# New orders in two attention stages, and the expert stage joined to the routing stage without a barrier

**Profile.** The page is one execution under the profiler, slowest core; times in us unless marked ns, Lnnn a source line. Parts: engine busy times, 40 slices in busy tenths (PEclk is TensorE's granted clock), DMA queues, the critical chain, the costliest instruction groups (busy, mean ns, idle before and its releaser), DMA issues. The chain is left out here.

```text
span 942.6 us, 26236 instructions
## 1 busy us (share of the span) xinstructions
PE 816.5 (87%) x9320; PEld 620.1 (66%) x9320; DVE 644.7 (68%) x1562; ACT 466.3 (49%) x1085; POOL 358.4 (38%) x326
## 2 busy tenths in 40 slices
PE   4799999999997999999799999999997880388882
PEld 2577777777775989988566666666666780255551
DVE  5888888888886656454577777777775458456561
ACT  2466666666664333233566666666666740023220
POOL 3455555555551410000243333444431110457763
PEclk9899999999999999999999999999999755599997
DMA  7432111111112500000001111111110498265542
GB/s 235 142 104 58 47 50 47 47 42 47 50 42 91 176 7 0 0 0 1 9 18 35 33 33 30 27 31 33 33 40 20 142 300 289 66 160 93 86 67 34
DMA packets 72603, 65.27 MB, mean 69 GB/s; under 512 B 26224, under 2 KB 67568, under 8 KB 72560
## 3 DMA queue, kind: packets, MB, share of 16 engines
q1 hardware_dynamic: 66416, 55.27, 19.2%
q0 software_dynamic: 6144, 9.44, 5.9%
HBM read 42.07 MB, written 14.22 MB: 60 GB/s over the span
## 5 line engine op out<-in xcount | busy, mean ns | idle before, releaser
L446 ACT ACTIVATE pr_t<-bank 128x512 f32<-128x512 f32 x128 | 76.5, 598 | 63.8 <-PE bank L342 63.0
L879 POOL TENSOR_TENSOR g_k_bd<-g_k_t,head_mask 128x1024 f32<-128x1024 f32 x32 | 60.6, 1893 | 123.7 <-ACT g_k_t L1058 123.7
L541 DVE TENSOR_REDUCE top<-bank 128x32 f32<-128x2048 f32 x32 | 73.3, 2292 | 31.9 <-PE bank L330 31.9
L342 PE MATMUL bank<-ident,sub 128*128 128x128 f32 x512 | 82.3, 283 | 3.2 <-ACT pr_t L446 2.2
L297 POOL TENSOR_TENSOR rot<-part_a,part_b 128x512 f32<-128x512 f32 x32 | 42.5, 1330 | 105.4 <-DVE part_b L562 105.4
L703 ACT ACTIVATE f_hid<-bank,b 128x128 f32<-128x128 f32 x128 | 36.5, 368 | 86.7 <-PE bank L649 86.7
L874 POOL TENSOR_TENSOR xres<-xres,g_out_bias 128x256 f32 (+1 forms) x32 | 23.3, 729 | 142.4 <-DVE g_xn L1082 142.4
L342 PEld LDWEIGHTS bank<-ident,sub 128*128 128x128 f32 x512 | 56.1, 141 | 31.9 <-issue 17.1
L545 DVE TENSOR_TENSOR sub<-bank,top 128x2048 f32<-128x2048 f32 x32 | 73.3, 2292 | 3.9
L312 POOL TENSOR_TENSOR k_bd<-qk_t,head_mask 128x1024 f32<-128x1024 f32 x32 | 60.6, 1893 | 19.6 <-ACT qk_t L469 19.6
L649 PE MATMUL bank<-f_xs_t,w 128*128 128x128 f32 x512 | 64.8, 281 | 0.0
(11 more groups left out here) (217 smaller groups left out, 2033.1 us busy)
## 6 DMA issues: line engine op xcount, KB each, us to landing
table<-r_row SPq DMA_DIRECT2D x16, 320.0 KB, 3.4
e_first_gu<-in_experts_in SPq DMA_DIRECT2D x6, 768.0 KB, 7.2
sums<-mixed SPq DMA_DIRECT2D x64, 64.0 KB, 1.9
parts_o<-mixed SPq DMA_DIRECT2D x64, 64.0 KB, 1.9
out<-xres SPq DMA_DIRECT2D x32, 128.0 KB, 1.7
e_w_gu<-in_experts_in SPq DMA_DIRECT2D x5, 768.0 KB, 6.1
xres<-in_x SPq DMA_DIRECT2D x2, 1152.0 KB, 10.3
e_first_d<-in_experts_out SPq DMA_DIRECT2D x6, 384.0 KB, 8.5
```

What stands on the lines that cost most here:

```text
L342: m = pe.transpose(b_pr[:, j * P:(j + 1) * P], sub[:, v, cols], k.ident[:, :])
L446: act.activation(pr_t[:, e, :, :].rearrange("p j q -> p (j q)"), b_pr[:, :], ACT.Exp).then_inc(a_exp, 1)
L541: dve.tensor_reduce(top[:, :], sc, AX.X, ALU.max).then_inc(a_top, 1)
L879: pool.tensor_tensor(k_bd[:, v, :, :, :, :].rearrange("p c b h s -> p (c b) h s"), k_t[:, v, :, :].rearrange("p c (b a s) -> p (c b) a s", ...
```

**Starting point.**

| | before |
|---|---|
| median of 3 runs | 938.52 us (937.81 to 940.73) |
| the profiled execution's own time | 944.39 us |
| its span | 942.6 us |
| TensorE matmul, busy | 816.5 us, 87% |
| VectorE, busy | 644.7 us, 68% |
| ScalarE, busy | 466.3 us, 49% |
| GpSimd, busy | 358.4 us, 38% |

**Computes.**

```python
x = x + _L0_xattn_ref(_layernorm(x), ctx_1024, pos, pos, ...)   # 32 heads of 8, rotary positions
x = x + _L0_ffn_ref(_layernorm(x), ...)                         # a feed-forward on the best half of the tokens
x = x + _L1_xattn_ref(_layernorm(x), ctx_1024, ...)             # 16 heads of 16, two kinds of keys
x = x + _L1_ffn_ref(_layernorm(x), ...)                         # 64 experts, 8 for each token, 64 slots each
# _L1_xattn_ref, the heart of the second attention:
q = _ln((x @ Wq + bq).reshape(b, s1, H, HD), qn_w, qn_b)
k, v = _ln(key part of y_main @ (Wk, Wv)), value part           # 48 keys; k_dca, v_dca: the last 16 keys
def _attn(q, k, v):
    p = jax.nn.softmax(jnp.einsum('bhqd,bhkd->bhqk', q, k) * SCALE, axis=-1)
    return jnp.einsum('bhqk,bhkd->bhqd', p, v)
ctx = _attn(q, k, v) + _attn(q, k_dca, v_dca)
return ctx @ Wo + bo
```

**Modification.** In the first attention each turn's work for TensorE, ScalarE and VectorE stands in another order: TensorE's turnings of the exponentials' inputs are moved apart, with the scores and other products between them, and VectorE adds the output to the residue after the rotary products. In the second attention the pipeline is six turns deep, with other orders on all engines; the scores are made in four row groups of 32 with 128 columns each (before: two of 64 with 256), so the block matrix of keys is half as large, and scores and outputs share four PSUM banks. The slots' stage and the experts stand in one block: GpSimd clears 25 semaphores of the first attention, raises `fresh`, and the experts use them again; the barrier between the blocks and the one at the end are gone. The routing uses other PSUM banks.

```diff
+EXPERT_SEMS = 25
...
-HR1 = H1 // KC // 2
+HR1 = H1 // KC // 4
...
@@ -360,10 +361,17 @@
             def step(n, i, u, on):
                 t, tk, a, w, g = n, n - 1, n - 2, n - 3, n - 5
                 v = 1 - u
+                if on[3]:
+                    turn(w, v, 0)
                 if on[2]:
                     scores(a, u)
+                if on[1]:
+                    pe.wait_ge(a_rot, tk + 1)
+                    for c in range(2 * KC):
+                        m = pe.transpose(b_qk[:, c * P:(c + 1) * P], rot[:, v, c * P:(c + 1) * P], k.ident[:, :])
+                    m.then_inc(a_rotT, 1)
                 if on[3]:
-                    turn(w, v, 0)
+                    turn(w, v, 1)
                 if on[0]:
                     pe.wait_ge(a_xn, t + 1)
                     if later(t, DEPTH0):
@@ -371,13 +379,7 @@
                     for c in range(KC):
                         m = pe.transpose(b_turn[:, c * P:(c + 1) * P], xn[:, u, c * P:(c + 1) * P], k.ident[:, :])
                     m.then_inc(a_xnT, 1)
-                if on[1]:
-                    pe.wait_ge(a_rot, tk + 1)
-                    for c in range(2 * KC):
-                        m = pe.transpose(b_qk[:, c * P:(c + 1) * P], rot[:, v, c * P:(c + 1) * P], k.ident[:, :])
-                    m.then_inc(a_rotT, 1)
                 if on[3]:
-                    turn(w, v, 1)
                     values(w, v, 0)
                 if on[2]:
                     pe.wait_ge(vals_done[u], 16 * i)
@@ -405,16 +407,19 @@
                     if not later(t, 1):
                         pe.wait_ge(a_weights, 16 * len(weights))
                     pe.wait_ge(keys_done[u], 16 * (i + 1))
-                    pe.wait_ge(a_xnTc, t + 1)
                     if on[2]:
                         pe.wait_ge(a_vbd, 2 * a + 2)
                     elif on[1]:
                         pe.wait_ge(a_qkt, tk + 1)
-                    for c in range(KC):
-                        pe.matmul(b_qk[:, 0:D], xn_t[:, u, c, :], wq[:, c, :], start=(c == 0), stop=(c == KC - 1))
-                    pe.matmul(b_qk[:, D:2 * D], keys_in[:, u, :], wk[:, :], start=True, stop=True).then_inc(a_qk, 1)
+                    pe.matmul(b_qk[:, D:2 * D], keys_in[:, u, :], wk[:, :], start=True, stop=True)
                 if on[3]:
                     turn(w, v, 3)
+                if on[0]:
+                    pe.wait_ge(a_xnTc, t + 1)
+                    for c in range(KC):
+                        m = pe.matmul(b_qk[:, 0:D], xn_t[:, u, c, :], wq[:, c, :], start=(c == 0), stop=(c == KC - 1))
+                    m.then_inc(a_qk, 1)
+                if on[3]:
                     values(w, v, 1)
                     values(w, v, 2)
                     values(w, v, 3).then_inc(a_pv, 1)
...
-                if on[0]:
-                    act.wait_ge(a_xnT, t + 1)
-                    if later(t, 2):
-                        act.wait_ge(a_qk, t - 1)
-                    act.activation(xn_t[:, u, :, :].rearrange("p c q -> p (c q)"), b_turn[:, 0:D],
-                                   ACT.Copy).then_inc(a_xnTc, 1)
                 if on[1]:
...
                     act.activation(qk_t[:, v, :, :].rearrange("p c q -> p (c q)"), b_qk[:, :], ACT.Copy).then_inc(a_qkt, 1)
                 if on[3]:
                     exps(1)
+                if on[0]:
+                    act.wait_ge(a_xnT, t + 1)
+                    if later(t, 2):
+                        act.wait_ge(a_qk, t - 1)
+                    act.activation(xn_t[:, u, :, :].rearrange("p c q -> p (c q)"), b_turn[:, 0:D],
+                                   ACT.Copy).then_inc(a_xnTc, 1)
...
-                if on[5]:
-                    dve.wait_ge(a_out, g + 1)
-                    dve.wait_ge(a_bias, g + 1)
-                    dve.tensor_tensor(tile_of(k.xres, g), b_turn[:, D:2 * D], tile_of(k.xres, g), ALU.add).then_inc(a_x1, 1)
-                    dve.wait_ge(a_x1, g + 1)
-                    dve.bn_stats(tile_of(k.raw, g), tile_of(k.xres, g)).then_inc(a_raw1, 1)
...
@@ -562,6 +561,12 @@
                         dve.tensor_tensor(dst[:, u, :].rearrange("p (h f e) -> p h f e", f=HD0 // 2, e=2), src,
                                           here.rearrange("p (a f) e -> p a f e", a=1).to_broadcast([P, 2 * H0, HD0 // 2, 2]),
...
+                    dve.wait_ge(a_out, g + 1)
+                    dve.wait_ge(a_bias, g + 1)
+                    dve.tensor_tensor(tile_of(k.xres, g), b_turn[:, D:2 * D], tile_of(k.xres, g), ALU.add).then_inc(a_x1, 1)
+                    dve.wait_ge(a_x1, g + 1)
+                    dve.bn_stats(tile_of(k.raw, g), tile_of(k.xres, g)).then_inc(a_raw1, 1)
             return step, late_sums, late_shifts
...
-        b_s, b_o = bank(0, 2), bank(2, 2)
+        shared = bank(0, 4).rearrange("p (m w) -> p m w", w=D)
+        b_s, b_o = shared[:, :, 0:P], shared[:, :, P:2 * P]
...
         kinds = ((0, slice(0, MAIN), MAIN), (1, slice(MAIN, S), DCA))
         rows_of_kind = (slice(0, 2 * MAIN), slice(2 * MAIN, P))
...
-                t, tk, w = n, n - 1, n - 3
+                t, th, f = n, n - 2, n - 5
                 v = 1 - u
+                if on[2]:
+                    pool.wait_ge(g_kt, 2 * th + 2)
+                    if later(th, 2):
+                        pool.wait_ge(g_s, th - 1)
+                    pool.tensor_tensor(
+                        k_bd[:, u, :, :, :, :].rearrange("p c b h s -> p (c b) h s"),
+                        k_t[:, u, :, :].rearrange("p c (b a s) -> p (c b) a s", b=2, a=1).to_broadcast([P, 2 * KC, HR1, S]),
+                        k.head_mask1[:, :].rearrange("p (a h e) -> p a h e", a=1, e=1).to_broadcast([P, 2 * KC, HR1, S]),
+                        ALU.mult).then_inc(g_kbd, 1)
...
-                if on[1]:
...
-            def scores_ready(a):
+            def scores(a, u):
                 pe.wait_ge(g_qt, a + 1)
                 pe.wait_ge(g_kbd, a + 1)
                 if later(a, 1):
                     pe.wait_ge(g_sub_s, 2 * a)
-
-            def scores(a, u):
+                else:
+                    pe.wait_ge(k.f_x2, NT)
+                if later(a, 2):
+                    pe.wait_ge(g_div, a - 1)
                 for c in range(KC):
-                    for r in range(2):
-                        rows = slice(64 * r, 64 * r + 64)
+                    for r in range(4):
+                        rows = slice(32 * r, 32 * r + 32)
                         for b in range(2):
-                            m = pe.matmul(b_s[64 * b:64 * b + 64, r * BANK + c * D:r * BANK + (c + 1) * D],
+                            m = pe.matmul(b_s[64 * b:64 * b + 64, 2 * r + c, :],
                                           q_t[rows, u, c, b * S:(b + 1) * S],
                                           k_bd[rows, u, c, b, :, :].rearrange("p h s -> p (h s)"), start=True, stop=True)
                 m.then_inc(g_s, 1)
...
             def values(w, v, e):
                 pe.wait_ge(g_exp, 2 * w + e + 1)
-                if e == 0:
+                if e == 1:
                     pe.wait_ge(g_vc, 2 * w + 2)
                     if later(w, 1):
                         pe.wait_ge(g_div, w)
-                    else:
-                        pe.wait_ge(k.f_x2, NT)
                 for j in range(4):
-                    hp = 4 * (j // 2) + 2 * e + j % 2
+                    hp = 4 * (j % 2) + 2 * e + j // 2
                     for b in range(2):
-                        m = pe.matmul(b_o[64 * b:64 * b + 64, hp * P:hp * P + VW1], pr_t[:, e, j, b * S:(b + 1) * S],
+                        m = pe.matmul(b_o[64 * b:64 * b + 64, hp, 0:VW1], pr_t[:, e, j, b * S:(b + 1) * S],
                                       v_bd[:, v, b, hp, :], start=True, stop=True)
                 return m
...
             def step(n, i, u, on):
-                t, tk, a, w, f = n, n - 1, n - 2, n - 3, n - 4
+                t, th, a, w, f = n, n - 2, n - 3, n - 4, n - 5
                 v = 1 - u
                 if on[2]:
-                    scores_ready(a)
+                    pe.wait_ge(g_hat_s, th + 1)
+                    if on[1]:
+                        pe.wait_ge(g_qk_s, th + 2)
+                    for c in range(2 * KC):
+                        m = pe.transpose(b_qk[:, c * P:(c + 1) * P], hat[:, u, c * P:(c + 1) * P], k.ident[:, :])
+                    m.then_inc(g_hatT, 1)
                 if on[3]:
-                    pe.wait_ge(g_sub_s, 2 * w + 2)
-                    turn(w, v, 0)
-                if on[2]:
-                    scores(a, u)
-                if on[0] and not on[3]:
-                    rows_turned(t, u)
-                if on[2]:
-                    pe.wait_ge(vals_done[u], 32 * i)
+                    pe.wait_ge(vals_done[v], 32 * (i - 1 + u))
                     if later(a, 1):
                         pe.wait_ge(g_vc, 2 * a)
                     else:
@@ -963,46 +972,49 @@
                         for b in range(2):
                             for h in range(2):
```

(199 more changed lines are left out.)

130 lines of the change are left out of this document (47 added, 83 removed).

**Estimate beforehand.** TensorE's list, with the waits inside it, was taken to set the turn in both attentions. Gains of 12 + 26 - 3 + 3 = 38 us gave 901 us, eased to 904, 8 times in 10 within 882 to 928.

**Effect.** Change in run time: -3.0%.

The changed kernel takes 912.57 us (910.91 to 913.83, 4 runs) against 939.62 us (937.81 to 945.65, 4 runs): ratio 0.9704, 95% interval 0.9656 to 0.9753, about 27 us less.

What follows compares the result with a forecast made beforehand.

Steps and rivals of the forecast that it cites:

- First attention: First attention: turnings moved apart let exponentials run under other products; 0.4 us off each of 30 turns, 12 us.
- Second attention: Second attention: sixth turn of depth and halved key matrix remove waits; 0.9 us over 29 turns, 26 us, less 3.
- The join: Slots' stage to experts: VectorE's 2.03 us gap goes, 2 us, and the barrier at the end, 1 us.
- The strongest way to the other side: Second attention: shared banks close a TensorE-VectorE loop 0.4 us over the turn, losing 13 us; kernel 940 us; slower overall 0.07.

Runs made afterwards that it cites:

- the query product earlier: Changed kernel with, in TensorE's first-attention list, the query product ahead of the fourth turning and the output product behind it: 919.11 us beside 938.28, ratio 0.9792.

**Why the prediction was right in the total and wrong in the first attention.**

**The total.** 904 us were forecast, 882 to 928, and 912.57 us were measured. The main cause of the 27 us is the second attention: its turn fell from 8.27 to 7.24 us, and with that part of the change alone the kernel took 913.93 us beside 938.28. Three terms were added up, 12 us for the first attention, 23 for the second and 3 for the joined stages; only the second came. That the total still lies inside the range is in part luck: the range was wide, and the one term that held was the largest.

**First attention: 12 us were forecast, about 1 us came.** The step that failed was to count a wait as gained because a row shows it and the new order fills it. Of the 0.4 us a turn that were taken off, 0.27 were a wait for ScalarE's exponential ahead of a turning and the rest a like wait ahead of the last values. The first did go, save for 2.3 us in all ahead of another turning (7.3 before); the second stayed, 8.6 us on 26 turns where it was 6.9. The new order also put the query product behind the fourth turning and the transposition of the rotary sum ahead of the second, and so closed a loop through three engines (TensorE, VectorE, GpSimd): query product, VectorE's two rotary products, GpSimd's sum, transposition, and through TensorE's list to the next query product. From start to start it is 4.48 us of TensorE's list, 1.17 for the query product, 1.37 for the rotary products and 1.32 for the sum, 8.34 us in all. TensorE now waits for the sum in every turn (8.7 us on 26 turns), where before the sum was ready 0.25 us early. That the loop sets the turn is shown, not only argued: with half of the sum left out the changed kernel's turn fell from 8.34 to 7.95 us, 12.0 us over the stage, and the old order's stayed at 8.38. What sets the turn of the old order is left open. With the first attention's new lists alone the kernel took 935.95 us beside 938.28, ratio 0.9972 (0.993 to 1.0015). So the time freed on TensorE turned into a new wait.

**Second attention: 23 us were forecast (26 less 3 for a deeper pipeline), 22.9 us came between the end of the first attention and the last residue of the second.** The sizes were right: between the first and the last residue of this attention 27.0 us were gained (254.4 to 227.4), and its first residue came 4.1 us later after the end of the first attention than before. The ground was only partly so. The prediction put the 0.9 us a turn to waits that more depth would cover. With the scores made again in two row groups of 64 with 256 columns, at the new depth and in the new orders, the turn rose from 7.24 to 7.95 us: about 0.7 of the 1.0 us hang on the quarters (four row groups of 32 with 128 columns). From the end of the first attention to the last residue all of the gain hangs on them: 418.7 us with the halves, 417.4 before the change and 394.5 with the quarters. What the quarters would give at the old depth was not run. 0.41 us of the 0.7 is TensorE's own time for the scores, 32 matmul records of 128 columns in 0.69 us for 16 of 256 columns in 1.09; the prediction had counted the smaller key matrix of GpSimd and not the scores themselves. The Trainium skill, page "TensorE: Matmul & The Clock Gate", Part 3, says that products of few rows whose operands lie in different row groups run at the same time in the array; the trace agrees, in that the columns are as many in all (32 x 128 for 16 x 256) and their time fell by over a third with four row groups for two.

**The join: 2 us between the blocks were forecast, and 1 us for the barrier at the end; neither came.** VectorE's gap of 2.03 us between the last slot and the first index is gone, but the experts behind it took 1.7 us longer, from the first index to the last indirect addition 123.8 us (898.45 - 774.65) for 122.2 (932.24 - 810.09). With either attention's new part alone, behind the barrier, this took 121.7 and 121.1 us; in the two other variants without the barrier, the query product earlier and the scores in halves, 122.4 and 123.8. The step that failed was to count the gap as time of the kernel without following the stage behind it. From that addition's start to the end of the span it is 10.4 us before (942.6 - 932.24) and 10.7 after (909.1 - 898.45). From the first instruction of the slots' stage to the end of the span the changed kernel took 166.1 us (909.1 - 742.96) and the kernel before 166.2 (942.6 - 776.41). The kernel with the second attention's part alone, which has both barriers, took 165.0 (911.2 - 746.15). Why the experts take longer without the barrier was not taken apart.

**The strongest way to the other side** was a loop through TensorE and VectorE in the second attention, by the banks that scores and outputs now share; it was to add 0.4 us to each turn. It did not close: that turn is 7.24 us. A loop of the same kind closed in the first attention, where none was looked for.

**Reading busy shares.** TensorE's matmuls showed 97% busy in the second attention before, and a turn still lost 1.0 us. The Trainium skill, page "Perfetto Trace Analysis", section "Identifying the Most-Contended Engine", says that the busy share of the matmuls is a poor measure of how near the engine is to its bound, since matmuls are pipelined; the trace agrees: the share of the weight loads, 68% before and 76% after, showed the room. Room is not yet a gain: in the first attention they filled 72% before and 70% after.

**What to carry to other kernels.**

In a software pipeline over several engines, before counting a wait as gained, follow each value that comes back to the same engine a turn later: add the durations and the list between its use and its return, in the new order. If that sum is near the turn, moving its producer later or its consumer earlier gives the gain away. A cheap test of such a loop is to shorten one step in it (here half of a sum) under both orders: only the order that the loop binds answers. A gap that goes is worth only what the end of the next stage gains by it. And where products use few rows, count the time of the products themselves under the finer row groups, and not only the smaller operand that they need.

**What the runs showed of the hardware that was not expected.**

The routing ran at half or full TensorE clock in executions whose routing code is the same. The windows of the kernel before:

```profile
740.00:750.00 10.00, 9.24 (x58) 7.80 (x56) 5.50 (x35) 9.10 (x24) 1.23 (x2) 0.80 0.51 160
750.00:760.00 10.00, 10.00 (x50) 10.00 (x49) 5.44 (x34) 6.03 (x17) 1.22 (x2) 0.50 1.04 376
```

And of the kernel with the first attention's new lists alone, which has the old routing:

```profile
740.00:750.00 10.00, 9.72 (x64) 8.21 (x63) 7.20 (x50) 8.53 (x22) 1.23 (x2) 0.86 0.52 170
750.00:760.00 10.00, 9.69 (x75) 8.24 (x76) 6.44 (x38) 9.61 (x26) 1.84 (x3) 1.00 1.04 356
```

PEclk, the third number from the end, is 0.50 (1.2 GHz) against 1.00 (2.4 GHz) in the second row of each. From the last residue to the slots' stage the first took 40.0 us (776.41 - 736.45) and the second 31.5 us (767.21 - 735.75). So 8.5 us of the difference between the two first profiles belong to the clock of one execution and not to the change. TensorE's longest wait between 700 and 745 us was the same in both, 2.8 us for the turned output of the attention. The half clock is not bound to the old routing either: the changed kernel with half of the rotary sum left out has the changed kernel's routing code and took 40.0 us at a granted clock of 0.50 (713 to 743 us), where the changed kernel took 30.3 (742.96 - 712.67). Why the clock stays at half in one execution and not in another is left open.
